# A graph network on one core: the last two layers written out over their groups, with four row buffers

**Profile.** How to read it: one execution, slowest core, us unless ns; L and a number is a source line. 1 busy time by engine, 2 the same in 40 slices (tenths; PEclk the granted TensorE clock), 3 DMA queues, 4 the chain that set the end, 5 groups by cost and what they waited for, 6 DMA issues and landing times. The chain is left out here.

```text
span 4661.2 us, 76364 instructions
## 1 busy us (share of the span) xinstructions
PE 3464.3 (74%) x26789; PEld 3149.8 (68%) x26789; DVE 1976.6 (42%) x4491; ACT 1298.0 (28%) x2124; POOL 3059.1 (66%) x2933
## 2 busy tenths in 40 slices
PE   4699999698869977996554444544668878888876
PEld 2467778598759977996444444444567778888876
DVE  6567775132343333334322222222554444444444
ACT  2344443100010000000322222222444444444444
POOL 2266663677577767774777777777067777777772
PEclk9899998699879988997665565565677777777775
DMA  2154444477557755674111111111211111111111
GB/s 91 44 179 159 170 160 153 143 255 248 177 161 239 253 180 198 235 240 166 40 39 39 39 39 39 39 39 39 70 44 42 41 41 42 42 41 42 41 41 32
DMA packets 194421, 503.61 MB, mean 108 GB/s; under 512 B 78522, under 2 KB 124858, under 8 KB 170298
## 3 DMA queue, kind: packets, MB, share of 16 engines
q1 hardware_dynamic: 104124, 334.21, 19.9%
q0 software_dynamic: 90112, 166.90, 15.1%
HBM read 397.36 MB, written 103.56 MB: 107 GB/s over the span
## 5 line engine op out<-in xcount | busy, mean ns | idle before, releaser
L633 POOL DMA_INDIRECT work_all<-parts_dram,idx_all x1120 | 1185.9, 1059 | 451.2 <-issue 331.1
L1138 PE MATMUL ps<-arena 128*120 128x288 bf16 x9016 | 1257.6, 291 | 46.8 <-POOL arena L626 46.8
L1138 PEld LDWEIGHTS ps<-arena 128*120 128x120 bf16 x9016 | 1143.7, 136 | 159.6 <-POOL arena L626 53.0
L1738 POOL DMA_INDIRECT arena<-table,idx_st x832 | 906.1, 1089 | 393.9 <-issue 265.3
L1242 POOL DMA_INDIRECT arena<-table,idx_st x832 | 788.3, 947 | 276.5 <-issue 254.1
L1947 PE MATMUL ps<-M,arena 96*128 96x96 f32 x1664 | 467.9, 381 | 188.8 <-DVE arena L1868 185.7
L1472 PE MATMUL ps<-arena 128*96 128x128 f32 x1664 | 368.7, 413 | 226.5 <-DMA arena<-table,idx_st 226.5
L1472 PEld LDWEIGHTS ps<-arena 128*96 128x96 f32 x1664 | 343.1, 274 | 240.8 <-issue 239.3
L828 DVE TENSOR_REDUCE spare<-ps 120x96 f32<-120x288 f32 (+1 forms) x324 | 147.9, 457 | 839.9 <-PE ps L1138 622.0
L1947 PEld LDWEIGHTS ps<-M,arena 96*128 96x128 f32 x1664 | 352.9, 262 | 195.1 <-issue 194.7
L475 DVE TENSOR_TENSOR aggX<-aggX,ps 96x128 f32 x208 | 59.1, 284 | 768.6 <-PE ps L1472 754.5
(11 more groups left out here) (332 smaller groups left out, 4885.7 us busy)
## 6 DMA issues: line engine op xcount, KB each, us to landing
arena<-blocks_dram SPq DMA_DIRECT2D x138, 1500.0 KB
blocks_dram<-arena SPq DMA_DIRECT2D x46, 1500.0 KB, 5.6
arena<-table,idx_st POOLq DMA_INDIRECT x1664
work_all<-parts_dram,idx_all POOLq DMA_INDIRECT x1120
parts_dram<-arena SPq DMA_DIRECT2D x28, 504.0 KB, 3.1
arena<-qtable SPq DMA_DIRECT2D x104, 72.0 KB
ea_dram<-arena SPq DMA_DIRECT2D x1, 4992.0 KB, 14.0
arena<-ea_dram SPq DMA_DIRECT2D x1, 4992.0 KB
```

Of the source, the lines that this page charges most:

```text
L633: eng.indirect_dma_start(out=gat_rows[kk % 3][:, u, :], out_offset=None, in_=parts_dram[:, :], in_offset=bass.IndirectOffsetOnAxis(ap=idx_ ...
L1138: last = nc.tensor.matmul(apply_ps[n % 2][0:w, :], blk[m % 3][:, b, 0:w], Hs[:, b, :], start=b == 0, stop=b == NB - 1)
L1738: eng.indirect_dma_start(out=rows[r][:, u, :], out_offset=None, in_=table[:, :], in_offset=bass.IndirectOffsetOnAxis(ap=idx_st[r][:, u:u + ...
```

**Timings so far.**

- median of 3 runs: 4660.06 us
- profiled execution, its own time: 4662.92 us
- its span in the trace: 4661.2 us
- mean granted TensorE clock: 0.792
- busy: TensorE matmul / VectorE / ScalarE / GpSimd: 3464.3 / 1976.6 / 1298.0 / 3059.1 us
- weighted layer, stretch 2220 to 3277 us: TensorE / VectorE / ScalarE / GpSimd busy: 528.68 / 287.91 / 299.10 / 788.31 us
- message layer, stretch 3405 to 4577 us: the same: 963.01 / 541.93 / 504.96 / 905.98 us

**Task.**

```python
def _L2_gnn_ref(feat, affine, mlp_w, mlp_b, src_idx, dst_idx):
    msgs = feat[src_idx] * affine[:, None]
    agg = jax.ops.segment_sum(msgs, dst_idx, num_segments=feat.shape[0])
    return jnp.concatenate([feat, agg], axis=-1) @ mlp_w.T + mlp_b

def _L3_gnn_ref(x, edge_index, edge_attr, W_node, ..., W_edge, ..., W_msg, ...):
    def _mlp(h, W, b, gamma, beta):      # linear, relu, batch norm over all rows
        ...
    node_feat = _mlp(x, W_node, b_node, g_node, beta_node)
    edge_feat = _mlp(edge_attr, W_edge, b_edge, g_edge, beta_edge)
    row, col = (edge_index[0], edge_index[1])
    message = jnp.concatenate([x[row], x[col], edge_feat], axis=1)
    message = _mlp(message, W_msg, b_msg, g_msg, beta_msg)
    agg = jax.ops.segment_sum(message, col, num_segments=node_feat.shape[0])
    return agg + node_feat
...
x = _layernorm(x + _L2_gnn_ref(x, edge_weight, ..., src, dst), axis=-1)
x = _layernorm(x + _L3_gnn_ref(x, edge_index, edge_attr_4, ...), axis=-1)
```

**Change tried.** Both layers lose their hardware loops over groups: the body is written out 104 times on each engine (the loop over K passes stays). The row buffers become four. The indirect DMAs read their indices straight from `idx_all`, the copies to `idx_st` go, and GpSimd waits itself for what frees a row buffer: the sum of the group four before (weighted), the VectorE addition of the group four before (message). Copies that staged loop-indexed operands go too: the edge row `ea_st`, the validity column `valid`, the node rows `stN` and the aggregate `sumT`. The weighted layer no longer stores its result to `table`, which the next block overwrites.

```diff
-        rows = [second(U * F).rearrange("p (u f) -> p u f", f=F) for i in range(2)]
+        rows = [second(U * F).rearrange("p (u f) -> p u f", f=F) for i in range(4)]
...
-            with nc.Block() as block:
-                @block.gpsimd
-                def _(eng):
-                    K = passes(eng)
-                    with eng.Fori(0, K) as k:
-                        with eng.Fori(0, NG // 4) as i:
-                            for r in range(4):
-                                eng.wait_ge(idx_staged, at(k, K, i * 4 + r) + 1)
-                                eng.wait_ge(summed, at(k, K, i * 4 + r) + 3)
-                                eng.sem_inc(loop_gate, 1)
-                                for u in range(U):
-                                    eng.indirect_dma_start(
-                                        out=rows[r % 2][:, u, :], out_offset=None, in_=table[:, :],
-                                        in_offset=bass.IndirectOffsetOnAxis(ap=idx_st[r][:, u:u + 1], axis=0)).then_inc(gathered[r % 2], 16)
+        with nc.Block() as block:
+            @block.gpsimd
+            def _(eng):
+                K = passes(eng)
+                with eng.Fori(0, K) as k:
+                    for g in range(NG):
+                        eng.wait_ge(summed, k * NG + g + 1)
+                        eng.sem_inc(loop_gate, 1)
+                        for u in range(U):
+                            eng.indirect_dma_start(
+                                out=rows[g % NROW][:, u, :], out_offset=None, in_=table[:, :],
+                                in_offset=bass.IndirectOffsetOnAxis(ap=idx_all[:, g, u:u + 1], axis=0)).then_inc(gathered[g % NROW], 16)
...
-                        nc.scalar.activation(sumT[r][0:F, :], aggT[:, bass.ds(c * CW, CW)], ACT.Copy).then_inc(nd_agg, 1)
...
-                @block.sync
-                def _(eng):
-                    new = X if residual else TAB
-                    with eng.Fori(0, NCH) as c:
-                        eng.wait_ge(nd_out, c + (ph * NCH + 3))
-                        eng.dma_start(table[bass.ds(c * CW, CW), :].rearrange("(b p) f -> p b f", p=P),
-                                      new[:, bass.ds(c * CB, CB), :]).then_inc(nd_dma, 16)
-                    eng.wait_ge(nd_dma, 16 * NCH * (ph + 1))
...
# message layer
-                    with eng.Fori(0, NG // 2) as i:
-                        for r in range(2):
-                            eng.wait_ge(idx_staged, (k + K * PH) * NG + i * 2 + r + 1)
-                            eng.sem_inc(loop_gate, 1)
-                            for u in range(U):
-                                eng.indirect_dma_start(
-                                    out=rows[r][:, u, :], out_offset=None, in_=table[:, :],
-                                    in_offset=bass.IndirectOffsetOnAxis(ap=idx_st[r][:, u:u + 1], axis=0)).then_inc(gathered[r], 16)
+                    for g in range(NG):
+                        eng.wait_ge(q["hs"], k * NG + max(g - 1, 2))
+                        eng.sem_inc(loop_gate, 1)
+                        for u in range(U):
+                            eng.indirect_dma_start(
+                                out=rows[g % NROW][:, u, :], out_offset=None, in_=table[:, :],
+                                in_offset=bass.IndirectOffsetOnAxis(ap=idx_all[:, g, u:u + 1], axis=0)).then_inc(gathered[g % NROW], 16)
...
-                        nc.vector.tensor_scalar(valid[s][:, :], w_all[:, bass.ds(g, 1), :].rearrange("p a u -> p (a u)"), 1.0, None, ALU.mult)
-                        nc.vector.tensor_scalar(ea_st[r][:, :], ea6[:, bass.ds(g, 1), :].rearrange("p a c -> p (a c)"),
-                                                1.0, None, ALU.mult).then_inc(q["ea"], 1)
...
-                    with eng.Fori(1, NG // 4 - 1) as i:
-                        for d in range(4):
-                            step(i * 4 + d, d, i * 2 + d // 2)
+                    for g in range(NG):
+                        step(g)
```

More of the change, by code:

```diff
@@ L112, in build @@
         crow = sb("crow", [1, F])
-        idx_st = [sb(f"idx_st{i}", [P, U], i32) for i in range(4)]
+        l_idx_sb = sb("l_idx_sb", [P, U], i32)
         erst = [sb(f"erst{i}", [F, 2]) for i in range(2)]
         small = sb("small", [P, 64])
-        valid = [sb(f"valid{i}", [P, U]) for i in range(4)]
         work_all = sb("work_all", [P, 4 * CB * P])
@@ L1164, in _ @@
                         product(r, c)
[L1167 to L1181, removed]
+        NROW = 4
+        summed, acc_done = sem("summed"), sem("acc_done")
+        gathered = [sem(f"gathered{i}") for i in range(NROW)]
+        oh_ready, k_link = sem("oh_ready"), sem("k_link")
+        eaT_ps, eaT_sb, er_ps = sem("eaT_ps"), sem("eaT_sb"), sem("er_ps")
+        er_relu, er_stat, est_done = sem("er_relu"), sem("er_stat"), sem("est_done")
+        nd_T, nd_xT, nd_mm, nd_evac, nd_bias = sem("nd_T"), sem("nd_xT"), sem("nd_mm"), sem("nd_evac"), sem("nd_bias")
+        nd_sum, nd_read, nd_out = sem("nd_sum"), sem("nd_read"), sem("nd_out")
+        nd_sq, nd_link, nd_var, nd_sd, c_link = sem("nd_sq"), sem("nd_link"), sem("nd_var"), sem("nd_sd"), sem("c_link")
+        xT = work[2]
         sq3 = big3[:, 0:CB * F].rearrange("p (b f) -> p b f", f=F)
@@ L1185, in build @@
         ea_ps2 = ps01[0:KE, 0, :].bitcast(bf16).rearrange("p (h e) -> p h e", h=2)
+        sum_ps = [ps6[0:F, 0:P], ps7[0:F, 0:P]]
         LN_FIRST, LN_SECOND = 2, 1
@@ new lines, in build, with _, hots, node_sums @@
+        roots = [NCH]
+        with nc.Block() as block:
[10 more added lines that the diff above has]
+                                in_offset=bass.IndirectOffsetOnAxis(ap=idx_all[:, g, u:u + 1], axis=0)).then_inc(gathered[g % NROW], 16)
+            @block.scalar
+            def _(eng):
+                K = passes(eng)
+                eng.sem_inc(eaT_sb, 1)
+                eng.sem_inc(er_stat, 1)
+                with eng.Fori(0, K) as k:
+                    for g in range(NG):
+                        n = k * NG + g
+                        if g % 2 == 0 and g // 2 < NCH:
+                            eng.wait_ge(nd_T, k * NCH + (g // 2 + 1))
+                            eng.wait_ge(nd_mm, k * NCH + (g // 2 + 1))
+                            eng.sem_inc(loop_gate, 1)
+                            nc.scalar.activation(xT[0:F, :], ps45[0:F, 0:CB, :].rearrange("p b n -> p (b n)"), ACT.Copy).then_inc(nd_xT, 1)
+                        eng.wait_ge(eaT_ps, n + 3)
+                        nc.scalar.activation(eaT[g % 2][:, :, :], ea_ps2, ACT.Copy).then_inc(eaT_sb, 1)
+                        eng.wait_ge(er_ps, n + 1)
+                        eng.wait_ge(est_done, n + 1)
+                        nc.scalar.activation(big[0:F, :], ps23[0:F, :, :].rearrange("p u e -> p (u e)"), ACT.Relu,
+                                             bias=cvec("b_edge"), accum_out=erst[g % 2][:, 0:1]).then_inc(er_relu, 1)
+                        eng.wait_ge(er_relu, n + 1)
+                        nc.scalar.activation(big2[0:F, :], big[0:F, :], ACT.Square, accum_out=erst[g % 2][:, 1:2]).then_inc(er_stat, 1)
+                for c in range(NCH):
+                    stddev(eng, ttr[c % 2], s1r[c % 2], v1r[c % 2], c)
+            @block.vector
+            def _(eng):
+                K = passes(eng)
+                eng.sem_inc(acc_done, 2)
+                eng.sem_inc(est_done, 2)
+                link = Chain(eng, k_link, 0, 4)
+                start_phase(link, aggT)
+                eng.wait_ge(nd_bias, 1)
+                link(nc.vector.tensor_copy(bias_bc[:, :], ps45[:, 0, 0:F]))
+                link.done()
+                eng.sem_inc(nd_evac, 1)
+                def hots(k, g):
+                    eng.wait_ge(summed, k * NG + (g + 3))
+                    for u in range(U):
+                        last = nc.vector.tensor_scalar(oh[g % 2][:, u, :], iotak[:, :], dstrel[:, g, u:u + 1], w_all[:, g, u:u + 1],
+                                                       ALU.is_equal, ALU.mult)
+                    last.then_inc(oh_ready, 1)
+                def node_sums(k, c):
+                    n = k * NCH + c
+                    cb = slice(c * CB, (c + 1) * CB)
+                    eng.wait_ge(nd_mm, n + 2)
+                    link = Chain(eng, c_link, n * 2, 2)
+                    link(nc.vector.tensor_tensor(RB[:, cb, :], ps45[:, 0:CB, 0:F], bias_bc[:, :].unsqueeze(1).to_broadcast([P, CB, F]), ALU.add))
+                    eng.sem_inc(nd_evac, 1)
+                    link(nc.vector.tensor_tensor(RB[:, cb, :], RB[:, cb, :], X[:, cb, :], ALU.add))
+                    link.done()
+                    eng.sem_inc(loop_gate, 1)
+                def into_nodes(k, g):
+                    add = accumulate(eng, aggT, g, sum_ps[g % 2])
+                    eng.wait_ge(summed, k * NG + (g + 5))
+                    eng.wait_ge(acc_done, k * NG + (g + 2))
+                    add().then_inc(acc_done, 1)
+                    eng.wait_ge(er_stat, k * NG + (g + 2))
```

(155 more changed lines are left out.)

282 lines of the change are left out of this document (12 added, 270 removed).

**Estimate beforehand.** The prediction took GpSimd's row gathers to set the pace in both layers. Savings of 15 + 9 + 16 + 15 = 55 us gave 4605 us, with a range of 4565 to 4640 us.

**Outcome.** Slower: a run takes 0.81% more time than it did.

The changed kernel took 4693.36 us (median of 10 runs, 4679.78 to 4705.25), the kernel before in the same series 4658.88 us (10 runs, 4644.42 to 4664.52). The ratio is 1.0081, with a 95% interval of 1.0064 to 1.0098. The profiled execution took 4705.14 us with a span of 4703.4 us, 42.2 us more than the span before.

A forecast was written before the change was run, and what follows sets the result against it.

The forecast's parts named there:

- GpSimd bounds both layers, and 1.244 us a gather is the floor: Both layers: GpSimd's 832 row gathers set the pace; at 1.244 us a step, 831 steps would take 1034 us.
- The start of the message layer, 16 us: Message layer start: the first gather no longer waits for ScalarE's index copy, so gathers start about 16 us earlier.
- The end of the weighted layer, 9 us for the aggregate copies and the table store: Behind the weighted gathers: ScalarE's 7 aggregate copies and the store of node rows to the table go, 9 us saved.
- The weighted gathers, 15 us back: Weighted layer: 21 us above the floor, from waits for indices, the freeing sum and loop turns; 15 us come back.
- The message gathers, 15 us back from two small copies that go: Message layer: of 137 us above the floor, mostly gathers stretched while VectorE works, removing two small copies a group saves 15 us.
- The way to the other side, code fetching that stalls: Written-out loops: fetching code stalls GpSimd or TensorE, 104 us over 208 groups, giving 4709 us; chance of slower 0.07.

**Why the prediction was wrong.**

**The main cause.** The change took a 0.21 us index copy off ScalarE's path in each message group. Two VectorE subtractions of the group thereby began 0.35 and 0.42 us earlier behind the addition of the gathered rows, and a gather that starts while such an operation runs waits for its end. The first subtraction had begun together with a gather, which mostly kept 0.94 us, and now begins 0.39 us ahead of it, which makes it 1.39 us long; the second had begun 0.59 us ahead of a gather (1.18 us) and now begins 0.21 us ahead of one (1.56 us). The message gathers grew by 65.5 us in all, 61.7 us of it behind these subtractions, and the kernel as a whole by 34 us. Two runs show it from both sides. Moving only that copy off the path in the kernel before, with nothing else changed, took it from about 4662 to 4731.8 us. Putting five small copies in front of the relu in the changed kernel, which pushes the first subtraction behind the start of the gather, took it from 4693 to 4605.0 us, although with three copies, which leave it just ahead, it had taken 4719.3 us.

In the profiled executions the miss is 97 us, and nearly all of it lies in two terms, both for the gathers themselves: the message layer from first to last gather was to fall by 15 us and grew by 53.1, and the weighted layer was to fall by 15 us and grew by 8.6.

**GpSimd bounds both layers, and 1.244 us a gather is the floor.** Right: in the message layer VectorE waited 341 us for rows after the change as it had 336 us before, in the weighted layer TensorE waited 493 us for them after 227 us, and the median gather stayed at 0.945 us. The gap behind a gather is 0.305 us, not 0.30, which puts the floor at 1038 instead of 1034 us; with five small copies in the message layer and the register operations back between the one-hots of the weighted one, the weighted layer took 1041 us from first to last gather.

**The start of the message layer, 16 us.** Right. The first gather came 18.4 us behind the first node square before (3404.8 less 3386.38) and 1.6 us after, so 16.8 us were gained, and since GpSimd sets the pace they were kept:

```profile
3392.26 0.95 ACT L1628 ACTIVATE work_all<-spare 96x896 f32<-96x896 f32 x1 [6.39 <-PEq L1444]
...
3393.89 0.94 POOL L1606 DMA_INDIRECT arena<-table,idx_all  x1 [105.41 <-DVEq L1671]
```

**The end of the weighted layer, 9 us for the aggregate copies and the table store.** Right in kind and a little too large: from the last weighted gather to the first node square it took 110.8 us before and 104.8 us after, 6.0 us less. What the copies and the store gave each was not tried.

**The weighted gathers, 15 us back.** The idle part came out in size: GpSimd's idle time between the first and the last gather fell by 14.5 us. It was not made of what the prediction named, though: nearly all of it lay in eight stops of about 2 us, seven of them exactly 112 gathers apart and ended by nothing that the profile shows. And the prediction took the length of the gathers as given, which is a step that failed here too. They grew by 23.2 us, and the layer became 8.6 us longer. Written out, the eight one-hot operations of a group no longer have a register operation between them, and gathers that start within the run of eight, or up to 0.3 us ahead of it, are held up. With the register operations put back the gathers fell to 792.7 us and the kernel took 4674.4 us, 19 us less.

**The message gathers, 15 us back from two small copies that go.** This is the step that failed. It saw rightly that gathers are stretched while VectorE works, but it charged the stretch by the amount of VectorE's work, so that less work had to mean less stretch. The stretch depends on which operation is running at the instant at which a gather starts. Most of the time in which VectorE works costs GpSimd nothing (it was busy for 542 us of the message layer before, and stretched the gathers by 121 us); 0.35 us of shift in a locked rhythm cost more than all removed work could give. Instead of falling by 15 us the message gathers grew by 65.5 us. The two removed copies of 0.17 and 0.20 us stood right behind the one-hot, but the gather of 1.79 us at 4010.08 that the prediction put beside them was waiting for the one-hot, whose end at 4011.05 lies 0.82 us before the gather's own:

```profile
4009.83 1.22 DVE L456 TENSOR_TENSOR arena<-iotak,dstrel 128x1024 bf16<-128x1024 f32 x1
```

The one-hot stayed, and with it what it costs (73.1 us before, 76.2 us after). The trace of the kernel before had it to be read: in one group a gather that began together with the first subtraction kept 0.94 us, and one that began 0.60 us into the second, of the same size, took 1.18 us.

**The way to the other side, code fetching that stalls.** The kernel did become slower, but not in that way. The two queues that load instructions moved 4.56 MB instead of 2.49 MB, and GpSimd's stops of over 0.4 us between gathers, 15 before (27 us above the usual gap), vanished altogether: the stops belonged to the looped kernel. Fourteen of the 15, seven in each layer, came exactly 112 gathers apart and lasted 2.0 to 2.2 us. Why the looped kernel had them was not tried.

The Trainium skill describes a mechanism that fits, in "SBUF — State Buffer", section "SBUF: two separate sides": VectorE and GpSimd arbitrate for one pair of SBUF ports by an exclusive lock, which an operation of VectorE in a two-port mode, or with two inputs in SBUF against a GpSimd operation that reads SBUF, keeps for its whole length while the other blocks. The traces agree on VectorE's side: a gather, which reads its indices from SBUF, ended 0.82 us behind the end of the subtraction that it found running. They differ on GpSimd's side, where the page has GpSimd hold the pair for its whole operation too: subtractions that began over 0.03 us into a running gather took their usual 0.96 us. The lock itself no trace shows.

**What to carry to other kernels.**

Where GpSimd issues gathers back to back beside VectorE, look at the instant at which each gather starts, not at busy shares: find the VectorE operations that are running then, and whether the rhythm locks them there. Removing work from an engine that is not the bottleneck can move its neighbours into a collision that costs more than the work, so after such a change compare the mean of the bottleneck's instructions with their median, in each layer. A median that stays with a mean that grows (945 ns beside 1089 and then 1168 ns here) was the sign of a wait inside the instruction, and a delay swept over a few doses shows whether it hangs on the phase.

**What the runs showed of the hardware.**

- An indirect gather takes 0.945 us alone, and in the message layer it ends 0.82 us behind the VectorE operation that it found running. Operations that began later in it left it alone there, so by estimate it needs the contended thing only in its first 0.12 us (0.945 less 0.82). In the weighted layer this does not hold: gathers that began 0.1 to 0.2 us ahead of a run of eight short operations took 1.15 us in the median.
- At a near tie the gather can win: the subtraction that began 0.04 us ahead of a gather took 1.03 instead of 0.96 us, and the gather kept 0.94 us. Over all traces together the tie turned at 0.045 us: a subtraction up to 0.044 us ahead of the gather was lengthened itself, and one from 0.045 us ahead held the gather up.
- Not all VectorE operations hold a gather up. Additions and subtractions with both inputs in SBUF and the one-hots do; a copy out of PSUM that ran as a gather began did not.
- Short VectorE operations in a row (eight of about 0.34 us each, 2.13 us in all) hold a gather up, but not to the end of the run as one long operation would: the 35 gathers that began 0.7 to 0.8 us into a run took 1.20 us in the median and the longest of all 1.67 us, where waiting for the end of the run would have made the former about 2.2 us. With a register operation between each two they took 0.97 to 1.00 us in the group shown, though the run lasts as long (2.14 us).
- Small ScalarE copies (128x8) in a row delay what follows by 0.10 us each, half the 0.19 to 0.21 us that the profile gives for one.
